# Array rows filled with zeros in four groups of matmuls

**Profiler page.** The page is one execution under the profiler, slowest core; times in us unless marked ns, Lnnn a source line. Parts: engine busy times, 40 slices in busy tenths (PEclk is TensorE's granted clock), DMA queues, the critical chain, the costliest instruction groups (busy, mean ns, idle before and its releaser), DMA issues. The chain is left out here.

```text
span 1205.1 us, 11593 instructions
## 1 busy us (share of the span) xinstructions
PE 747.3 (62%) x4423; PEld 350.0 (29%) x4423; DVE 844.4 (70%) x1099; ACT 622.9 (52%) x550; POOL 43.8 (4%) x37
## 2 busy tenths in 40 slices
PE   4601355694596475759948934734447343799998
PEld 2400122331232232343323323333233331322222
DVE  6789797998898999754564488576775767442232
ACT  6777798999999999614111203232123321312232
POOL 0000000000000000000000020120301200000000
PEclk9555676798698778868967966676566767867798
DMA  8867422322332333320030093933539001000000
GB/s 294 300 269 277 156 70 76 117 97 80 107 121 80 96 106 105 104 54 1 0 139 1 1 279 141 279 141 153 127 139 278 0 0 19 1 0 9 0 9 18
DMA packets 74262, 127.88 MB, mean 106 GB/s; under 512 B 24353, under 2 KB 58913, under 8 KB 70633
## 3 DMA queue, kind: packets, MB, share of 16 engines
q1 hardware_dynamic: 74216, 127.29, 31.7%
HBM read 92.26 MB, written 35.01 MB: 106 GB/s over the span
## 5 line engine op out<-in xcount | busy, mean ns | idle before, releaser
L876 PE MATMUL ps<-big 128*32 128x128 f32 (+8 forms) x1200 | 297.6, 533 | 69.2 <-POOL big L550 57.9
L876 PEld LDWEIGHTS ps<-big 128*32 128x32 f32 (+6 forms) x1200 | 111.0, 182 | 244.4 <-issue 194.5
L1576 DVE TENSOR_TENSOR big<-big 128x4096 f32<-128x4096 f32 x32 | 140.2, 4420 | 16.2 <-ACT big L679 10.3
L672 ACT ACTIVATE big<-work,lnw,prm 128x1024 f32<-128x1024 f32 x128 | 146.7, 1229 | 0.4
L876 PE MATMUL ps<-big,amp 128*64 128x512 f32 x512 | 125.8, 648 | 0.0
L679 ACT ACTIVATE big<-big,cst 128x8192 f32<-128x8192 f32 x16 | 114.0, 7126 | 2.0 <-DVE big L1566 1.9
L1974 DVE TENSOR_TENSOR big<-big,ps 128x512 f32<-128x512 f32 x64 | 44.0, 688 | 84.0 <-ACT big L849 83.7
L876 PE MATMUL ps<-work 128*64 128x512 f32 (+2 forms) x192 | 70.2, 680 | 48.9 <-DVE work L1370 29.0
L849 ACT ACTIVATE big<-ps,big 128x512 f32<-128x512 f32 x64 | 43.9, 687 | 107.3 <-PE ps L876 107.2
L876 PE MATMUL ps<-pos,cf 128*32 128x128 f32 x512 | 27.2, 345 | 114.9 <-ACT pos L688 114.6
L1563 DVE TENSOR_SCALAR big<-work,prm 128x1024 int32<-128x1024 f32 x128 | 94.0, 809 | 0.6
(11 more groups left out here) (324 smaller groups left out, 1080.9 us busy)
## 6 DMA issues: line engine op xcount, KB each, us to landing
mode_tables_t<-big SPq DMA_DIRECT2D x16, 1024.0 KB, 5.2
pos<-mode_tables_t SPq DMA_DIRECT2D x32, 512.0 KB, 3.6
mode_tables<-pos SPq DMA_DIRECT2D x32, 512.0 KB, 2.7
big<-mode_tables_t SPq DMA_DIRECT2D x4, 4096.0 KB, 12.7
big<-mode_tables SPq DMA_DIRECT2D x4, 4096.0 KB, 12.5
big<-taps SPq DMA_DIRECT2D x4, 4096.0 KB, 26.3
pos<-rates_and_turns SPq DMA_DIRECT2D x16, 512.0 KB, 7.8
big<-rates_and_turns SPq DMA_DIRECT2D x4, 2048.0 KB, 13.5
```

The source lines that it names most:

```text
L672: ins = A(eb[p][:, j, sc], xq[:, j], ACT.Exp, scale=prm[:, b, st + j, 9 + sc:10 + sc], bias=lsw[:, sc:sc + 1])
L876: return pe.matmul(out, lhsT, rhs, start=start, stop=stop)
L1576: TT(w, w, q, ALU.mult).then_inc(par["mul_done"][p], 1)
```

**Old kernel.**

| what | value |
|---|---|
| median of 3 runs (lowest, highest) | 1215.09 us (1202.15, 1242.65) |
| profiled execution, its span | 1206.87 us, 1205.1 us |
| TensorE busy (matmuls) | 747.3 us, 62% |
| VectorE busy | 844.4 us, 70% |
| ScalarE busy | 622.9 us, 52% |
| mean granted TensorE clock | 0.748 |

**Computes.**

```python
h = h + _L0_attn_ref(_layernorm(h))   # gates: g = sigmoid(mn @ Wg + bg), 64 -> 256; o = (att @ v) * g
h = h + _L1_attn_ref(_layernorm(h))   # 4 state-space layers, in each:
...                                   #   z = einsum('oh,bhl->bol', Wout, gelu(y)) + bout   64 -> 128
...                                   #   z1 * sigmoid(z2)
h = h + _L1_ffn_ref(_layernorm(h))    # 8 experts, top 2:
...                                   #   h = relu(einsum('td,edh->teh', x, W1) + b1)       64 -> 128
...                                   #   y = einsum('teh,ehd->ted', h, W2) + b2;  out = einsum('ted,te->td', y, combine)
```

**Change tried.** The four groups of products contract over all 128 rows; the rows that carried nothing before now meet zeros in the weights, so that the sums stay the same. The gate weights get a tile of their own with two copies, each with its other half zeroed; the projection weights get two tiles in the same way; the expert weights and both operands of the weight spreading are cleared in the rows that nothing else writes. VectorE does the clearing, and copies the projection weights in two instructions a layer where it was one.

```diff
+        wgz = cut(28192, 2, HC)
-        w4l = sb("w4l", [P, P])
+        w4l = [sb("w4l", [P, P]), cf[:, 132:132 + P]]
-        sel = cut(14336, E1 * P // 2, parts=24, dt=BF16).rearrange("p (e q) -> p e q", e=E1)
-        cmtp = cut(12288, L * B // 2, parts=24, dt=BF16)
-        x65 = cut(8192, 32, P, parts=65)
+        sel = cut(14336, E1 * P // 2, dt=BF16).rearrange("p (e q) -> p e q", e=E1)
+        cmtp = cut(12288, L * B // 2, dt=BF16)
+        x65 = cut(8192, 32, P)
-        w1e = cut(24576, E1, P, parts=64)
+        w1e = cut(24576, E1, P)
...
-                rows = slice(64 * (b % 2), 64 * (b % 2) + 64)
-                mm(ps[:, 5 + u % 3, :], wqkvg[rows, 3, P * g:P * g + P], mnt[rows, b // 2, 512 * j:512 * j + 512])\
+                mm(ps[:, 5 + u % 3, :], wgz[:, b % 2, P * g:P * g + P], mnt[:, b // 2, 512 * j:512 * j + 512])\
                     .then_inc(s["gate_ps"], 1)
...
-                            ins = mm(ps[64 * jj:64 * jj + 64, 4 * half + u, :], w4l[rows, 64 * half:64 * half + 64],
-                                     yt[rows, 512 * k:512 * k + 512])
+                            ins = mm(ps[64 * jj:64 * jj + 64, 4 * half + u, :], w4l[c2][:, 64 * half:64 * half + 64],
+                                     yt[:, 512 * k:512 * k + 512])
...
-                mm(ps[:, n % 3, :], w1e[:, e], x65[0:64, 4 * c:4 * c + 4, :].rearrange("p t q -> p (t q)"))\
+                mm(ps[:, n % 3, :], w1e[:, e], x65[:, 4 * c:4 * c + 4, :].rearrange("p t q -> p (t q)"))\
                     .then_inc(s["hh_ps"], 1)
...
+            v.memset(wgz[64:128, 0], 0.0)
+            v.memset(wgz[0:64, 1], 0.0)
...
+            od(v.memset(w4l[0][64:128, :], 0.0))
+            od(v.memset(w4l[1][0:64, :], 0.0))
...
-                TC(w4l[:, :], wo4[:, bass.ds(l, 1), :].rearrange("p a o -> p (a o)"))
+                for c2 in range(2):
+                    rows = slice(64 * c2, 64 * c2 + 64)
+                    TC(w4l[c2][rows, :], wo4[rows, bass.ds(l, 1), :].rearrange("p a o -> p (a o)"))
...
+            od(v.memset(cut(14336, 512), 0.0))
+            od(v.memset(cut(12288, 2048), 0.0))
+            od(v.memset(w1e[64:128], 0.0))
...
-            v.memset(x65[64:65].rearrange("p t q -> p (t q)"), 1.0).then_inc(s["mask_ready"], 1)
+            v.memset(x65[64:128].rearrange("p t q -> p (t q)"), 1.0).then_inc(s["mask_ready"], 1)
```

More of the change, by code:

```diff
@@ L469, in _ @@
             for j, n in enumerate(("Wq", "Wk", "Wv", "Wg")):
-                load(wqkvg[0:64, j], a["L0_attn_" + n], s["w_in"])
-                load(wqkvg[64:128, j], a["L0_attn_" + n], s["w_in"])
+                for r in range(2):
+                    rows = slice(64 * r, 64 * r + 64)
+                    load(wqkvg[rows, j] if j < 3 else wgz[rows, r], a["L0_attn_" + n], s["w_in"])
             load(wo, a["L0_attn_Wo"].rearrange("(g p) d -> p g d", p=P), s["w_in"])
@@ L518, in _ @@
             sp.wait_ge(s["us_out"], 1)
-            load(w1e, a["L1_ffn_W1"].rearrange("e d f -> d e f"), s["s_in"])
+            load(w1e[0:64], a["L1_ffn_W1"].rearrange("e d f -> d e f"), s["s_in"])
             load(w2e, a["L1_ffn_W2"].rearrange("e f d -> f e d"), s["s_in"])
@@ L859, in _ @@
                 act.wait_ge(s["ct_ps"], c + 1)
-                A(cmtp[:, 512 * c:512 * c + 512], ps[0:24, 3, :], ACT.Copy).then_inc(s["ct_out_a"], 1)
+                A(cmtp[0:24, 512 * c:512 * c + 512], ps[0:24, 3, :], ACT.Copy).then_inc(s["ct_out_a"], 1)
             for n in range(8, 69):
@@ L1204, in z @@
                     jp, c2 = u // 2, u % 2
-                    rows = slice(64 * c2, 64 * c2 + 64)
                     for half in (1, 0):
@@ L1913, in _ @@
             v.wait_ge(s["s_in"], S4_IN + 16 * 7)
-            TC(sel.rearrange("p e q -> p (e q)").rearrange("p (e q) -> p e q", e=E1), bc(selr, P))
+            TC(sel[0:24], bc(selr, P))
             TT(wg32[64:65, 0:E1], bgx[64:65, 0], bgx[64:65, 1], ALU.add).then_inc(s["mask_ready"], 1)
-            v.memset(x65[64:65].rearrange("p t q -> p (t q)"), 1.0).then_inc(s["mask_ready"], 1)
+            v.memset(x65[64:128].rearrange("p t q -> p (t q)"), 1.0).then_inc(s["mask_ready"], 1)
             for k in range(4):
@@ L1959, in _ @@
                 v.wait_ge(s["ct_ps"], c + 1)
-                TC(cmtp[:, 512 * c:512 * c + 512], ps[0:24, 4, :]).then_inc(s["ct_out_d"], 1)
+                TC(cmtp[0:24, 512 * c:512 * c + 512], ps[0:24, 4, :]).then_inc(s["ct_out_d"], 1)
             v.wait_ge(s["gates_ps"], 4)
```

**After the run.** New time over old: 0.9612, so faster.

The changed kernel takes 1153.35 us (median of 4 runs, 1148.83 to 1159.15) against 1210.99 us for the kernel before (4 runs); the ratio is 0.9612 with a 95% interval of 0.9518 to 0.9706. That ratio is taken over fast executions alone; the plain quotient of the two medians, with one slow execution among those of the kernel before, is 0.952. The changed kernel is faster, clearly outside the noise, and faster than the forecast's range.

The account below looks back on a forecast made before the run. The prediction took TensorE to set the end in the last stage, busy throughout at a mean clock of 0.78. Terms -27 - 4 + 1 + 2 + 1 = -27 on 1207 us gave 1180 us, range 1164 to 1212.

Parts of the forecast that it names:

- The clock: Last stage: granted clock follows how much of the array is used, so 128 rows raise it from 0.78; -27 us.
- the last stage's remainder: Last stage: padding itself costs TensorE nothing, so 137 x 0.78 = 107 us remain at full clock, at most 30 us saved.
- The state-space layers: Four layers: lost overlap costs 3.7 us a layer at low clock, later two projections give back 1.8 each; about +1 us.
- Gates: Attention gates, 64 rows, 10.4 us at clock 0.52: full clock would save 5 us, say 4.
- Clears: DVE zeroing before the last stage: about 3.1 us, about 1 hidden behind a turning product; +2. Other clears below 1.
- rows of zeros leave the clock where it was: Strongest contrary case: only lost overlap and clears remain, kernel about 1225 us; slower overall was given 0.10.

**Why the prediction was right in direction and too small.**

**The main cause.** The last stage, bound by TensorE, fell from 137.1 to 95.3 us, 41.8 of the 53.7 us that the profiled span lost; with the padding kept in that stage alone it took 95.3 us too and the kernel 1163.4 us, 0.9708 of before. The stage runs in steps, each a first-layer product of one expert (64 rows before) and a product that spreads that expert's combine weight over all partitions (24 rows before); after every fourth step come second-layer products, with 128 rows all along. Two things make up the gain. With the spreading product left on 24 rows and the first layer on 128, the row count still changes at every step, but the clock averages 0.97 instead of 0.78, and the stage takes 110.9 us: 26.2 us are the clock's. Giving the spreading 128 rows as well takes the stage to 95.3 us, 15.6 us less. Of these some 14 come from neighbours of equal row count, whose weights are loaded during the product before: 42 steps take 1.07 us where they took 1.37, and those around second-layer products mostly 3.14 where they took 3.24. The rest, under 2 us, is the clock, which rises sooner at the start (mean 0.99).

**The clock: right in size, the rule behind it only in part.** The forecast took the clock to follow how much of the array is used and gave the last stage 27 us for it; 26.2 were measured. "How much is used" is as far as the runs go. TensorE was busy almost throughout in all combinations, and only first-layer products on 64 rows with spreading on 24 let the clock fall again and again; 64 with 64, 64 with 128, 128 with 64 and 128 with 24 all held it once it was up. So using only half the rows in the longest product was not enough to bring it down. The Trainium skill, page "TensorE: Matmul & The Clock Gate", Part 1, says that the clock is set by how busy the engine has recently been, with 1.2 and 2.4 GHz as its two states. The two levels are what the stretches show (0.50 and 1.00); busy as the profile counts it was 136.98 of 137.00 us at a mean of 0.78, so that column does not tell which level to expect.

**The failed step: the last stage's remainder.** The forecast said that padding itself changes nothing where products run one after another, and so that 137 x 0.78 = 107 us must remain at full clock and 30 us is the most that can be saved. The changed stage needs 95.25 x 0.99 = 94 us. The 107 us held a hidden 0.30 us in most steps, spent because a weight load for another row count waits until the running product ends. It stood in the trace before (weight loads, start us, us, instruction, idle time of the load queue), in a stretch where the granted clock was 1.00:

```profile
1167.30 0.09 PEld L876 LDWEIGHTS ps<-big 24*128 24x128 bf16 x1 [0.76 <-issue]
1167.61 0.29 PEld L876 LDWEIGHTS ps<-big 64*128 64x128 f32 x2 [0.23 <-issue]
1168.67 0.09 PEld L876 LDWEIGHTS ps<-big 24*128 24x128 bf16 x1 [0.76 <-issue]
```

A step came every 1.37 us, with the spreading weights (bf16) loaded 0.76 us after the last first-layer load. That the profile called TensorE busy all through hid it. The Trainium skill, page "TensorEngine Tiling (Array Packing)", Key Properties, says that changing the tiling mode drains TensorE; the trace agrees, with 0.30 us a step for two changes.

**The state-space layers: wrong sign.** The forecast put the four state-space layers at +1 us, because two projections that overlapped on different row halves would become serial. They did (3.66 us for both at full clock, about the 3.71 that the pair took before at the low clock), but the later two fell to 1.94 us in every layer, from 3.68 in most of them before, and so did the transposes between them, from 1.11 to 0.66; the layers lost 12.2 us. Some of that is the state of the clock on entry: with the old projections and only the last stage padded, the layers took 302.7 us against 309.3 before. All six traces with padded projections, 293.0 to 297.2 us, lie below both, so by these eight traces the padding is worth 5.5 us or more in the layers, up to 16.3.

**The gates and the clears: near.** Gates: forecast -4 for the attention's sixteen gate products. From the first of them to the transposes behind the last, 34.5 us became 30.2, at a clock of 1.00 where a stretch of 10.4 us had run at 0.52; with the gates put back it took 35.4 us, and 30.2 in all six traces with padded gates. So 4.3 of the 5.6 us that the attention lost are theirs; the other 1.3 lie ahead of the gates, where nothing was changed. Clears: forecast +2 before the last stage, measured +3.1. They sum to 3.16 us; the 1.27 us that VectorE used to wait for the turning product are hidden as forecast, but pauses of 1.2 us before and between the clears take that back.

**Sum.** Forecast 1180 us from 1207, with a range of 1164 to 1212; measured 1153.35, below the range. On the profiled spans the loss was 53.7 us where 27 were forecast. The last stage gave 14.8 us more than its term (-41.8 against -27) and the layers 13.2 more (-12.2 against +1); together that is 28 us, and the other terms take about 1 back. The chance that rows of zeros leave the clock where it was, priced at 1225 us, did not come about: rows of zero weights held the clock up.

**Still open:** by what measure the clock weighs rows, gaps and time. Five of the six combinations of row counts held it, two theories of the experiments fell on them, and four of the combinations rest on one execution each.

**What to carry to other kernels.**

Where TensorE is busy and its granted clock is not full, try giving neighbouring products the same row count and as many rows as they can have; in this kernel zeros served. Look at the distances between weight loads at full clock: a load that comes only after the product before it has ended is time that the busy share counts as work. Padding forgoes the overlap of products on different row halves, so weigh it against the clock: at full clock the unpadded pair took 1.97 us and the padded pair 3.66.

**What the runs showed of the hardware.**

- A change of row count between neighbouring products cost 0.30 us a step of two changes at full clock (1.37 us against 1.07), between 128 and 64 rows as much as between 128 and 24 or 64 and 24.
- With first-layer and spreading products both on 64 rows, and 128-row products after every fourth step, the clock stayed at 0.50 for 15.6 us and was then at 1.00 for 84 us.
- Products of 64x64 on different row halves ran side by side: sixteen records on both halves took 1.97 us at full clock, as long as eight records of 64 rows (1.93 us) or eight of 128 rows (1.94 us).
